# Layer 1's self-attention: the first maxima placed among the second chunk's splits, the values and the second batch's normalisation

## What was changed

The first-chunk key and query splits of batch 0 are followed at once by the maxima; the second chunk's key split, its query split, the second batch's centring, the values of batch 0 and the second batch's turn stand behind the first, second, third and fourth maximum and behind "parts". The first-chunk splits of batch 1 stand behind unit 1, the second-chunk ones behind unit 4 instead of unit 3. `segment` has a new argument that puts steps behind a given entry of its list of maxima.

```diff
-def segment(names, inserts, lead):
+def segment(names, inserts, lead, among={}):
...
             while at < min(want, len(first)):
                 out.append(first[at])
+                out += among.get(at, [])
                 at += 1
...
     inserts = {}
-    insert(3, ("split", "sa1", "k", 1, 1), ("split", "sa1", "q", 1, 1))
+    insert(1, ("split", "sa1", "k", 1, 0), ("split", "sa1", "q", 1, 0))
+    insert(4, ("split", "sa1", "k", 1, 1), ("split", "sa1", "q", 1, 1))
     insert(6, ("v", "sa1", 1))
     insert(8, ("load", "mlp_sa1"))
     insert(29, ("prepare", "sa1"))
-    parts["B"] = segment(["sa1"], inserts, 4)
+    among = {0: [("split", "sa1", "k", 0, 1)], 1: [("split", "sa1", "q", 0, 1)], 2: [("centre", "moe", 1)],
+             3: [("v", "sa1", 0)], 4: [("turn", "moe", 1)]}
+    parts["B"] = segment(["sa1"], inserts, 4, among)
...
     steps += [("combine", 0), ("stats", "moe", 0), ("centre", "moe", 0), ("combine", 1)]
-    steps += [("turn", "moe", 0), ("stats", "moe", 1)] + split_steps("sa1", "k", 0)
-    steps += [("centre", "moe", 1)] + split_steps("sa1", "q", 0) + [("turn", "moe", 1), ("v", "sa1", 0)]
-    steps += [("split", "sa1", "k", 1, 0), ("split", "sa1", "q", 1, 0)]
+    steps += [("turn", "moe", 0), ("stats", "moe", 1), ("split", "sa1", "k", 0, 0), ("split", "sa1", "q", 0, 0)]
     steps += parts["B"][2] + [("mlp", "sa1")]
```

## What the kernel has to compute

```python
# end of layer 0
x = _layernorm(x + _moe(x, router_w, router_b, e_w1, e_b1, e_w2, e_b2), ln3_g, ln3_b)
# layer 1: MODEL_DIM 256, HEAD_SIZE 64, N_HEADS 4
def _mha(x, ctx, wq, wk, wv, wo):
    b, s, d = x.shape
    t = ctx.shape[1]
    q = (x @ wq).reshape(b, s, N_HEADS, HEAD_SIZE)
    k = (ctx @ wk).reshape(b, t, N_HEADS, HEAD_SIZE)
    v = (ctx @ wv).reshape(b, t, N_HEADS, HEAD_SIZE)
    scores = jnp.einsum('bqhd,bkhd->bhqk', q, k) / jnp.sqrt(jnp.float32(HEAD_SIZE))
    attn = jax.nn.softmax(scores, axis=-1)
    out = jnp.einsum('bhqk,bkhd->bqhd', attn, v).reshape(b, s, d)
    return out @ wo
x = x + _mha(x, x, sa_wq, sa_wk, sa_wv, sa_wo)
x = x + _swiglu(x, samlp_wg, samlp_wu, samlp_wd)
x = x + _mha(x, y, ca_wq, ca_wk, ca_wv, ca_wo)
x = x + _swiglu(x, camlp_wg, camlp_wu, camlp_wd)
```

## Baseline

| | before |
|---|---|
| median of 3 runs | 1077.32 us |
| the profiled execution | 1076.83 us, its span 1075.1 us |
| TensorE, VectorE, ScalarE busy | 948.8, 666.9, 534.2 us |
| 640 to 652 us: TensorE, VectorE, ScalarE busy | 3.25, 5.80, 2.07 of 12 us, granted clock 0.50 |
| 652 to 664 us | 7.97, 3.78, 9.40 of 12 us, clock 0.92 |
| 664 to 670 us | 3.72, 3.83, 1.80 of 6 us, clock 0.80 |
| 670 to 680 us | 7.37, 3.28, 4.62 of 10 us, clock 0.95 |
| 680 to 702 us | 17.85, 13.50, 8.32 of 22 us, clock 0.92 |
| 702 to 716 us | 14.00, 9.15, 4.38 of 14 us, clock 0.89 |
| 716 to 730 us | 14.00, 8.84, 4.54 of 14 us, clock 1.00 |
| one maximum on VectorE in this stage | 1.23 us |

### Its profile

How to read it: one execution, slowest core, us unless ns; L and a number is a source line. 1 busy time by engine, 2 the same in 40 slices (tenths; PEclk the granted TensorE clock), 3 DMA queues, 4 the chain that set the end, 5 groups by cost and what they waited for, 6 DMA issues and landing times. The chain is left out here.

```text
span 1075.1 us, 15268 instructions
## 1 busy us (share of the span) xinstructions
PE 948.8 (88%) x5718; PEld 615.0 (57%) x5718; DVE 666.9 (62%) x1025; ACT 534.2 (50%) x978; POOL 116.4 (11%) x94
## 2 busy tenths in 40 slices
PE   7999999999998747799999906899799899998997
PEld 4555544333333333699999903455478565544686
DVE  4667789888885254577667634564564277755733
ACT  3455446777778602687887604333343304334521
POOL 9000300020000205000000063000100300000200
PEclk9999999999999968799999957999899999999999
DMA  8435404010200018576766330030000640110001
GB/s 268 148 126 121 72 33 139 21 52 22 100 31 12 1 40 286 184 235 211 239 206 228 109 88 1 1 118 1 1 1 1 137 98 1 61 59 0 1 1 40
DMA packets 72489, 93.85 MB, mean 87 GB/s; under 512 B 17688, under 2 KB 52256, under 8 KB 72128
## 3 DMA queue, kind: packets, MB, share of 16 engines
q1 hardware_dynamic: 70240, 88.68, 26.8%
q0 software_dynamic: 1536, 4.20, 1.2%
q10 hardware_dynamic: 640, 0.00, 0.0%
HBM read 65.86 MB, written 17.30 MB: 77 GB/s over the span
## 5 line engine op out<-in xcount | busy, mean ns | idle before, releaser
L1087 DVE TENSOR_REDUCE negmax<-a_bank 128x2 f32<-128x1024 f32 (+2 forms) x240 | 260.9, 1114 | 40.0 <-PE a_bank L738 19.3
L1502 ACT ACTIVATE probs<-b_bank 128x512 f32<-128x512 f32 (+1 forms) x302 | 163.4, 589 | 126.7 <-PE b_bank L769 67.6
L805 PE MATMUL o_bank<-probs,vx 128*32 128x512 f32 (+2 forms) x636 | 123.8, 582 | 2.3 <-ACT probs L1502 2.3
L780 PE MATMUL b_bank<-arena_r 64*128 64x512 f32 (+3 forms) x384 | 85.5, 443 | 17.8 <-ACT probs L1502 11.5
L877 PE MATMUL b_bank<-parts_r,arena_r 128*128 128x256 f32 x720 | 89.0, 283 | 2.1 <-ACT probs L1560 1.4
L889 PE MATMUL a_bank<-arena_r 128*128 128x256 f32 x720 | 89.7, 285 | 0.0
L877 PEld LDWEIGHTS b_bank<-parts_r,arena_r 128*128 128x128 f32 x720 | 87.0, 191 | 2.9 <-ACT probs L1560 1.9
L889 PEld LDWEIGHTS a_bank<-arena_r 128*128 128x128 f32 x720 | 87.2, 192 | 0.0
L780 PEld LDWEIGHTS b_bank<-arena_r 64*128 64x128 f32 x384 | 37.6, 185 | 84.1 <-ACT probs L1502 49.2
L726 PE MATMUL a_bank<-arena_r 64*128 64x512 f32 (+3 forms) x384 | 82.0, 435 | 3.7 <-DVE negmax L1087 1.9
L1291 DVE TENSOR_TENSOR arena_r<-arena,arena_r 128x2048 fp32r<-128x2048 f32 x30 | 67.6, 2289 | 16.2 <-ACT arena_r L1551 16.2
(11 more groups left out here) (196 smaller groups left out, 1437.6 us busy)
## 6 DMA issues: line engine op xcount, KB each, us to landing
arena<-in_L_xattn_e_w SPq DMA_DIRECT2D x30, 1024.0 KB, 5.4
arena_r<-parts_r SPq DMA_DIRECT2D x42, 256.0 KB
arena_r<-scratch_kr SPq DMA_DIRECT2D x24, 256.0 KB, 10.5
scratch_kr<-parts_r SPq DMA_DIRECT2D x8, 512.0 KB
sent<-in_ctx SPq DMA_DIRECT2D x15, 256.0 KB, 3.1
oT<-sent SPq DMA_DIRECT2D x15, 256.0 KB, 4.1
arena_r<-scratch_k SPq DMA_DIRECT2D x12, 256.0 KB, 4.5
arena<-in_ctx SPq DMA_DIRECT2D x2, 1024.0 KB, 8.0
```

What stands on the lines that cost most here:

```text
L780: mm = pe.matmul(banks[e][:, i * w:(i + 1) * w], k, q, start=True, stop=not a.causal, skip_group_check=i > 0)
L805: mm = pe.matmul(o_bank[at:at + w, q0:S], v_head(a, v_tile(a, b, kt), g * a.G + j), p, start=(kt == 0), stop=(kt == a.KT - 1), tile_positi ...
L1087: dve.tensor_reduce(negmax[:, gi % 2, half, qt, j:j + a.per_job], scores, AX.X, ALU.max, negate=True).then_inc(*a_free.next(step))
L1502: act.activation(prob_bufs[n % ring][:, 0:w], b_slot(key)[:, 0:w], ACT.Exp, scale=a.scale)\
```

## Forecast, written ahead of the run

Bound by latency, not work: TensorE waiting for ScalarE's copies and VectorE's subtraction. An early start wins 5.2 us, given back behind the second unit; clock losses add 1 to 3 us: 1079 us, range 1074 to 1083.5.

## Measured

The changed kernel takes 1093.1 us (median of 20 runs) against 1078.65 us of the kernel before beside it (20 runs). Its profiled execution took 1094.06 us with a span of 1092.3 us. One run of the kernel before (1657 us) and two of the changed kernel (1363 and 1099.57 us) fell in a slower state and are not in the ratio.

What follows compares the result with a forecast made beforehand.

Steps and rivals of the forecast that it cites:

- the stage is bound by ScalarE's copies and VectorE's subtraction: From 650.72 to about 702 us TensorE waits for ScalarE's copies (4.90 us for two chunks) and VectorE's subtraction (1.41 us).
- Where the waits fall: Among the first four maxima, each maximum queues on VectorE behind a split waiting for ScalarE; first unit at 686.3 us.
- the early start wins 5.2 us: First key and query chunks ready at about 660.7 us; first unit at 686.3 instead of 691.55 us, 5.2 us won.
- it is given back behind the second unit: TensorE projects moved chunks (3.6 us), then idles about 4.5 us; second batch's values at 708.4 us, 708.27 before.
- slow matmuls add 1 to 3 us: After the idle stretch matmuls run slow for a while, first values 5.41 us instead of 3.5; 1 to 3 us added.
- The rival outcome: Idle stretches hidden by queued work, most of the 5.2 us kept, 1073 us; faster by over 0.5% had chance 0.09.

## Afterwards

### Why the prediction was wrong

**The main cause of the loss.** The kernel took 1093.1 us instead of 1078.65. In the stage that the change reorders, from the first split of layer 1 to the second batch's values, TensorE's clock stood at 1.2 GHz for about 36 us instead of 14 (an estimate from the granted clocks, 0.74 over 69.0 us and 0.88 over 57.6 us). The same matmuls keep TensorE busy 52.2 us instead of 44.5, and they lie on the path: a split takes 3.6 us instead of 2.0, the first maximum's scores 2.1 instead of 1.2. With its waits filled by matmuls that nobody reads, which kept the clock at 0.96 in the stage, the changed kernel took 1077.9 us instead of 1093.1; the kernel before, filled likewise, took 1075.6 us. So of the 14.5 us between the two kernels 2.3 are left when the clock is mostly held up in both.

**Which part of the change does it.** The change has a head (the second chunk's splits, the values and the second batch's normalisation go in between the first four maxima) and a tail (the second batch's splits go from ahead of the maxima to behind the units). With the tail alone the kernel took 1079.35 us, no different from before; adding the head to it brings the changed kernel's 1093.1 us. One microsecond of the 7.7 us of slower matmuls is not the order's doing: the first eight matmuls, which stand where they stood, took 6.27 us instead of 5.29, and 6.4 us in the kernel with the tail alone.

**Why the clock falls.** In the changed head TensorE works in short runs (a split, a maximum), each of which waits for ScalarE's copies and VectorE's subtraction of a split ahead of it, with idle stretches of 3.8, 3.0 and 2.1 us between the runs. The clock was high in these waits and low in the work: 1.00 from 658 to 660 us with 0.09 us of matmuls, 0.50 from 662 to 666 us with 4.00, 1.00 from 668 to 670 us with 0.37, and 0.50 from 672 to 684 us. That the waits inside the stage let it fall, and not chiefly TensorE's idle 27 us just ahead of it, is shown by filling them apart. With filler ahead of the stage alone the clock was 1.00 from 653 to 659 us, fell again behind the wait of 4.6 us, and the kernel stayed at 1089.8 us; with filler in the stage alone it took 1084.6 us. Neither alone gives the 1077.9 us of the kernel filled in both places, which also had more filler in the stage (56 matmuls instead of 27). Why the old order fared better is not shown: there the clock stayed at 1.00 from 654 to 667 us, with TensorE busy 7.04 of 13 us and waits of 2.25 and 2.40 us.

The Trainium skill, "TensorE: Matmul & The Clock Gate", section "HAM oscillation — how this bites in real kernels", describes a kernel whose TensorE waits between short runs of matmuls and drops to the low clock each time. The changed kernel's trace agrees (0.50 in the work behind the waits of 3.8, 3.0 and 2.1 us), with waits for ScalarE and VectorE in place of the DMA waits of that example; the trace of the kernel before agrees only in part, as its waits of 2.25 and 2.40 us left the clock at 1.00.

**Point by point.**

- *That the stage is bound by ScalarE's copies and VectorE's subtraction, and its length reaches the end*: right. The stage grew by 11.4 us and the span by 17.2.
- *Where the waits fall*: right. The prediction laid the steps out at matmul times of the high clock, but for the first splits, and put the first unit 35.6 us behind the first split and the second batch's values 57.7 us behind it. The changed kernel with its waits filled had them 34.6 and 58.3 us behind.
- *That the early start wins 5.2 us*: a wrong comparison. It set a layout with hardly any slow matmuls against the measured 40.8 us of the kernel before, which had more of them. With the waits filled in both, the changed order reaches the first unit 2.0 us earlier (34.6 against 36.7 us); at their own clocks it is 1.6 us later (42.4 against 40.8). Nor did the early start need the new head: with the tail alone the first unit came 34.6 us behind the first split, with no filler.
- *That it is given back behind the second unit*: right. The 4.5 us wait is there (4.58), and the tail alone, which has the same wait, took 1079.35 us. The harm is in the head, by the 13.7 us between that kernel and the changed one. The reverse, the new head with the second batch's splits ahead of the next maxima, took 1087.9 us; its one trace, of its fastest execution, shows idle time and not the clock.
- *That slow matmuls add 1 to 3 us*: the step that failed. Matmuls keep TensorE busy 7.7 us longer in the stage, and over the kernel about 12 of the 14.5 us go when the waits are filled in both kernels. The slow clock was treated as a mishap of a few matmuls behind one long wait; here it took in nearly all matmuls of the head, up to 684 us. The layout already had a wait ahead of the first maximum, the second query split and the fourth maximum, and the clock was not worked out from them.
- *The rival outcome*, that the idle stretches are hidden by queued work and the time is 1073 us, did not come. The chance of 0.12 for slower by over 0.5% was far too small for a change whose gain was nil and whose side effect was only guessed.

**What stays open.** In the profiled execution 1.1 us were lost ahead of the stage and 4.6 us behind it, where the step order is the same. Which rule sets the clock, so that the old order's waits left it high and the new order's did not, was not found. Behind the stage too matmuls ran slow: 16 that turn the softmax denominators, at 774 us, took 3.54 us against 1.92. The changed kernel's runs that are in the ratio spread from 1082.2 us (granted clock 0.948) to 1096.3 us (0.931), the kernel before's from 1075.6 to 1081.3. Why one execution keeps its clock better than the next, and whether the losses behind the stage follow from the stage or only from where the later waits fall, was not tried.

### What to carry to other kernels

Before interleaving steps of an engine to start something early, lay out its queue and look at where its waits fall: cutting the work of TensorE into short runs with a wait ahead of each can cost more through the clock than the waits themselves, here 7.7 us of slow matmuls beside 3.7 us of idle time. Try the parts of such a change apart: here one part alone had the early start and cost nothing. Compare a layout at the high clock only with another layout at the high clock. To separate clock from waits, fill the same waits in both kernels with matmuls that nobody reads and compare those.

### What the runs showed of the hardware

- The granted clock can be high in the waits and low in the work. In the changed kernel it was 1.00 from 658 to 660 and from 668 to 670 us, with 0.09 and 0.37 us of matmuls, and 0.50 from 662 to 666 us, with 4.00 us of them.
- Neither the busy share nor the wait just ahead tells the level. In the kernel before the clock was 1.00 from 654 to 667 us, with TensorE busy 7.04 of 13 us and waits of 2.25 and 2.40 us, and 0.50 from 668 to 671 us, inside a run of matmuls that had begun behind a wait of 1.17 us.
- Filler just ahead of the stage did not help much. With 24 us of it up to 644 us, the clock was 0.50 from 649 to 652 us, behind a wait of 3.7 us, 1.00 from 653 to 659 us, and low again at the first maximum, behind 4.6 us of idle time; the stage took 68.2 us instead of 69.0.
- Eighteen unread matmuls in waits (8, 6 and 4 of them, 1.9, 1.5 and 1.0 us) kept it at 2.4 GHz from 662 to 688 us and delayed nothing: behind each of them TensorE still waited 1.7 to 2.1 us.
